# Masked attention over an adjacency matrix: another lead-in, an f16 product of x, and small work on ScalarE

### What is the reference?

```python
def _L0_gnn_ref(xx_anchor, input, adj, weight):
    TEMPERATURE = 0.07
    NEG_PAD = jnp.float32(-2 ** 32 + 1)
    anchor_adj = jnp.einsum('md,de,ne->mn', xx_anchor, weight, input)
    scores = jnp.where(adj > 0, anchor_adj, NEG_PAD)
    atten = jax.nn.softmax(scores / TEMPERATURE, axis=1)
    return atten @ input
x = _layernorm(x + _L0_gnn_ref(x, L0_gnn_input, adj, L0_gnn_weight), axis=-1)
```

### Which lines change?

- TensorE's product of x with the weight becomes three f16 matmuls of halves in place of one f32 matmul; ScalarE and VectorE make the halves (`x_high`, `x_low`, `w_half`).
- In the lead-in TensorE runs matmuls whose result nothing reads (`keep_busy`). Two blocks of k are turned ahead of the first step, two more after two steps, and the later eight come four steps later than before.
- The work on x for the next group (`rows_at`, `x_at`, `q_at`) has other steps; that of group 1 moves from step -3 to 13, from 17 to 19 and from 25 to 23.
- ScalarE takes `even_rows` and the normalization from GpSimd, which computes `shift` for it. The last group's normalization is shared by VectorE and ScalarE.
- GpSimd makes its first mask after the second low part of v, the second after the fourth.
- The transposes by DMA of the first four blocks of rows stand ahead of some loads of adj in the queue.

```diff
-        xT = sb("xT", [P, TILES * P], f32)
+        xT = [sb(f"xT_{h}", [P, TILES * P], f16) for h in ("high", "low")]
...
+        def group_at(t, step, first):
+            return next((g for g in range(1, GROUPS) if t == (48 * g + step if g > 1 else first)), None)
+
+        def rows_at(t):
+            return group_at(t, -51, 13)
+
+        def even_at(t):
+            return group_at(t, -48, 16)
+
         def x_at(t):
-            g = (t + 31) // 48
-            return g if (t + 31) % 48 == 0 and 1 <= g < GROUPS else None
+            return group_at(t, -45, 19)
 
         def q_at(t):
-            g = (t + 23) // 48
-            return g if (t + 23) % 48 == 0 and 1 <= g < GROUPS else None
-
-        def rows_at(t):
-            g = (t + 51) // 48
-            return g if (t + 51) % 48 == 0 and 1 <= g < GROUPS else None
+            return group_at(t, -29, 23)
+
+        def norm_at(t):
+            g, k = divmod(t - 74, 48)
+            return (g, k // 2) if 0 <= g < GROUPS - 1 and k in (0, 2, 4, 6) else None
 
         def late_k_at(t):
-            j = (t + LEAD_IN) // 4
+            j = (t + LEAD_IN - 4) // 4
             return K_EARLY + j if (t + LEAD_IN) % 4 == 0 and 0 <= j < KB - K_EARLY else None
 
...
+            def turned_behind(m):
+
+                return [C for C in range(N_TILES - 8) if m == min(3 * C + 13, 2 * C + 17)]
...
-                load_adj(2 * n)
-                load_adj(2 * n + 1)
-                if n >= 8:
-                    turn_rows(n - 8)
+                for m in (2 * n, 2 * n + 1):
+                    load_adj(m)
+                    for C in turned_behind(m):
+                        turn_rows(C)
             for C in range(N_TILES - 8, N_TILES):
                 turn_rows(C)
             store(GROUPS - 2)
-            for i in range(0, TILES, 2):
-                sp.wait_ge(last_ready, i + 2)
-                to = out[((GROUPS - 1) * TILES + i) * P:((GROUPS - 1) * TILES + i + 2) * P, :]
-                sp.dma_start(to.rearrange("(t p) d -> p t d", p=P), o_sb[:, i:i + 2]).then_inc(stored, 16)
+            last = out[(GROUPS - 1) * TILES * P:, :].rearrange("(t p) d -> p t d", p=P)
+            sp.wait_ge(last_ready, 2)
+            sp.dma_start(last[:, 0:2], o_sb[:, 0:2]).then_inc(stored, 16)
+            sp.wait_ge(out_ready, TILES * (GROUPS - 1) + 2)
+            sp.dma_start(last[:, 2:4], o_sb[:, 2:4]).then_inc(stored, 16)
             sp.wait_ge(stored, 16 * (GROUPS + 1))
 
...
-            def even_rows(g):
-                pool.wait_ge(xres_in[g % X_RING], 16 * (g // X_RING + 1))
-                pool.wait_ge(x_rec_ready, g + 1)
-                if g:
-                    pool.wait_ge(turned, turn_of["x", g - 1] + 1)
-                for i in range(TILES):
-                    last = nc.gpsimd.tensor_scalar(x_even[:, i], x_res[:, g % X_RING, i], x_rec[:, i:i + 1], 1.0,
-                                                   ALU.mult, ALU.mult)
-                last.then_inc(x_even_ready, 1)
-
-            def normalize(g):
-                pool.wait_ge(stats_ready, TILES * (g + 1))
-                wait(pool, stored, 16 * g)
-                steps.done(nc.gpsimd.tensor_scalar(rstd[:], meanvar[:, :, 1], 1.0, EPS, ALU.mult, ALU.add))
-                steps.done(nc.gpsimd.tensor_tensor(rstd[:], rstd[:], half[:], ALU.pow))
-                for i in range(TILES):
-                    nc.gpsimd.tensor_scalar(o_sb[:, i], x_res[:, g % X_RING, i], meanvar[:, i, 0:1], rstd[:, i:i + 1],
-                                            ALU.subtract, ALU.mult).then_inc(out_ready, 1)
-
             def root_variance(g):
                 pool.wait_ge(stats_ready, TILES * (g + 1))
                 steps.done(nc.gpsimd.tensor_scalar(rstd[:], meanvar[:, :, 1], 1.0, EPS, ALU.mult, ALU.add))
-                nc.gpsimd.tensor_tensor(rstd[:], rstd[:], half[:], ALU.pow).then_inc(rstd_ready, 1)
-
-            even_rows(0)
+                steps.done(nc.gpsimd.tensor_tensor(rstd[:], rstd[:], half[:], ALU.pow))
+                steps.done(nc.gpsimd.tensor_tensor(shift[:], meanvar[:, :, 0], rstd[:], ALU.mult))
+                nc.gpsimd.tensor_scalar(shift[:], shift[:], -1.0, 0.0, ALU.mult, ALU.add).then_inc(norm_ready, 1)
+
             for n in range(N_TILES):
-                g, r = divmod(n, THIRDS * TILES)
-                if r == 8 and g + 1 < GROUPS:
-                    even_rows(g + 1)
-                if r == 2 and g >= 2:
-                    normalize(g - 2)
-                if n == 1:
+                if n % (THIRDS * TILES) == 0 and n >= 2 * THIRDS * TILES:
+                    root_variance(n // (THIRDS * TILES) - 2)
+                if n == 0:
+                    pool.wait_ge(v_low, 2)
+                make_mask(2 * n)
+                if n == 0:
                     pool.wait_ge(v_low, K_EARLY)
-                make_mask(2 * n)
                 wait(pool, row_low_ready, n - 5)
                 make_mask(2 * n + 1)
-            normalize(GROUPS - 2)
+            root_variance(GROUPS - 2)
             root_variance(GROUPS - 1)
 
...
-                nc.tensor.matmul(b[:], w_sb[:], xT[:], start=True, stop=True).then_inc(turned, 1)
+                    pe.wait_ge(wlow_set, 1)
+                nc.tensor.matmul(b[:], w_half[0][:], xT[0][:], start=True, stop=False)
+                nc.tensor.matmul(b[:], w_half[0][:], xT[1][:], start=False, stop=False)
...
+            def keep_busy(count):
+
+                for _ in range(count):
+                    nc.tensor.matmul(O[:], ident16[:], qT[0][:, 0], start=True, stop=True)
+
             pe.wait_ge(ident_ready, 1)
             turn_magnitudes(1)
             spread_powers(1)
             turn_x(0)
             product_of_x(0)
+            pe.wait_ge(ident16_ready, 1)
+            pe.wait_ge(qhigh_set, 1)
+            keep_busy(6)
             turn_magnitudes(2)
+            keep_busy(3)
             spread_powers(2)
-            pe.wait_ge(ident16_ready, 1)
-            for j in range(K_EARLY):
-                turn_k(j)
+            keep_busy(6)
+            turn_k(0)
+            turn_k(1)
             for t in range(FIRST, LAST):
+                if t == FIRST + 2:
+                    turn_k(2)
+                    turn_k(3)
+                if FIRST + 4 < t <= 0 and t % 4 == 0:
+                    keep_busy(4)
...
+            def even_rows(g):
+                act.wait_ge(xres_in[g % X_RING], 16 * (g // X_RING + 1))
+                act.wait_ge(x_rec_ready, g + 1)
+                if g:
+                    act.wait_ge(turned, turn_of["x", g - 1] + 1)
+                for i in range(TILES):
+                    last = nc.scalar.activation(x_even[:, i], x_res[:, g % X_RING, i], ACT.Copy, scale=x_rec[:, i:i + 1])
+                last.then_inc(x_even_ready, 1)
+
+            def normalize(g, i):
+                act.wait_ge(norm_ready, g + 1)
+                wait(act, stored, 16 * g)
+                nc.scalar.activation(o_sb[:, i], x_res[:, g % X_RING, i], ACT.Identity, bias=shift[:, i:i + 1],
+                                     scale=rstd[:, i:i + 1]).then_inc(out_ready, 1)
+
+            def x_high(g):
                 act.wait_ge(turned, turn_of["x", g] + 1)
                 if g:
                     act.wait_ge(turned, turn_of["q", g - 1] + 1)
-                nc.scalar.copy(xT[:], bank("x", g)[:]).then_inc(xT_ready, 1)
+                nc.scalar.activation(xT[0][:], bank("x", g)[:], ACT.Copy, scale=X_SHIFT).then_inc(xhigh_set, 1)
 
...
 -                nc.scalar.activation(qT[0][:, g % 2], bank("q", g)[:], ACT.Copy, scale=q_scale[:]).then_inc(qhigh_set, 1)
+                nc.scalar.activation(qT[0][:, g % 2], bank("q", g)[:], ACT.Copy, scale=Q_SHIFT).then_inc(qhigh_set, 1)
 
...
-            copy_xT(0)
+            even_rows(0)
+            x_high(0)
             act.wait_ge(scales_ready, 1)
+            nc.scalar.activation(w_half[0][:], w_sb[:], ACT.Copy, scale=w_scale[:]).then_inc(whigh_set, 1)
             q_high(0)
             act.wait_ge(scales_ready, 2)
             for j in range(K_EARLY):
                 v_high_part(j)
             copy_k(1)
-            v_high_part(K_EARLY)
             copy_k(3)
...
+                if even_at(t) is not None:
+                    even_rows(even_at(t))
+                if norm_at(t) is not None:
+                    normalize(*norm_at(t))
+            normalize(GROUPS - 1, 2)
+            normalize(GROUPS - 1, 3)
 
...
+            def x_low(g):
+                dve.wait_ge(xhigh_set, g + 1)
+                if g:
+                    dve.wait_ge(turned, turn_of["q", g - 1] + 1)
+                nc.vector.scalar_tensor_tensor(out=xT[1][:], in0=bank("x", g)[:], scalar=X_SHIFT, in1=xT[0][:],
+                                               op0=ALU.mult, op1=ALU.subtract).then_inc(xlow_set, 1)
...
+                if U == 1 and i >= 1:
+                    dve.wait_ge(v_low, 4 * (i - 1) + 2 * part + 2)
...
-                dve.wait_ge(rstd_ready, 1)
+            def normalize_last(tiles):
```

(55 more changed lines are left out.)

### What does the profiler show before the change?

The page is one execution under the profiler, slowest core; times in us unless marked ns, Lnnn a source line. Parts: engine busy times, 40 slices in busy tenths (PEclk is TensorE's granted clock), DMA queues, the critical chain, the costliest instruction groups (busy, mean ns, idle before and its releaser), DMA issues.

```text
span 964.7 us, 15722 instructions
## 1 busy us (share of the span) xinstructions
PE 924.5 (96%) x4926; PEld 508.1 (53%) x4926; DVE 875.0 (91%) x1641; ACT 650.5 (67%) x827; POOL 709.8 (74%) x699
## 2 busy tenths in 40 slices
PE   2789999999999999999999999999999999999995
PEld 1345555555555555555555555555555555555553
DVE  6898899899899899999999999989989989989985
ACT  2676766667666776766776766777666766667772
POOL 2998676976877877877787787687697687787620
PEclk9989999999999999999999999999999999999998
DMA  9699999999999999999999999999999999999953
GB/s 296 195 231 252 264 264 265 237 251 260 237 257 269 242 272 251 253 260 269 258 257 258 259 271 247 253 258 271 268 238 252 268 246 273 264 239 260 201 95 66
DMA packets 360131, 237.03 MB, mean 246 GB/s; under 512 B 304624, under 2 KB 323184, under 8 KB 360048
## 3 DMA queue, kind: packets, MB, share of 16 engines
q1 hardware_dynamic: 360048, 236.03, 101.3%
HBM read 157.35 MB, written 3.15 MB: 166 GB/s over the span
## 4 chain that ended last, share of the span: by engine, by line
PE 77%; DVE 13%; issue 7%; ACT 2%; DMA 0%; DVEq 0%; POOL 0%; POOLq 0%; ACTq 0%; SPq 0%
PE O L429 11%; PE O L431 11%; PE O L430 11%; PE S L411 10%; PE S L413 10%; PE S L412 10%; PE T L388 10%; DVE scores L621 5%; DVE rows L656 3%; DVE acc L671 1%; PE T L395 1%; PE T L369 1%; ACT scores L489 1%; DVE v_low L595 1%; DVE x_res L699 1%
## 5 line engine op out<-in xcount | busy, mean ns | idle before, releaser
L287 POOL TENSOR_SCALAR mask<-adj_sb 128x1024 bf16<-128x1024 int32 x288 | 327.9, 1139 | 179.5 <-DVE rows L656 152.5
L489 ACT ACTIVATE scores<-scores,nbias,e_row 128x2048 f32<-128x2048 f32 x144 | 301.6, 2094 | 149.9 <-DVE nbias L631 149.9
L289 POOL TENSOR_SCALAR mask<-mask 128x1024 bf16<-128x1024 bf16 x288 | 314.5, 1092 | 23.9
L646 DVE SCALAR_TENSOR_TENSOR pT<-T,pT 128x512 f16<-128x512 f32 x288 | 197.6, 686 | 52.5 <-ACT pT L502 47.1
L411 PE MATMUL S<-kT,qT_high 128*128 128x512 f16 x576 | 220.4, 383 | 1.9 <-DVE half_peak L621 1.8
L412 PE MATMUL S<-kT,qT_high 128*128 128x512 f16 x576 | 220.1, 382 | 0.0
L413 PE MATMUL S<-kT,qT_low 128*128 128x512 f16 x576 | 219.8, 382 | 0.0
L429 PE MATMUL O<-pT,v_high 128*128 128x512 f16 x576 | 218.3, 379 | 0.9 <-DVE pT L646 0.6
L431 PE MATMUL O<-pT,v_low 128*128 128x512 f16 x576 | 218.3, 379 | 0.0
L430 PE MATMUL O<-pT,v_high 128*128 128x512 f16 x576 | 218.3, 379 | 0.0
L502 ACT ACTIVATE pT<-T 128x512 f16<-128x512 f32 x288 | 168.3, 584 | 58.9 <-PE T L388 58.9
(11 more groups left out here) (77 smaller groups left out, 587.9 us busy)
## 6 DMA issues: line engine op xcount, KB each, us to landing
adj_sb<-in_adj_dram SPq DMA_DIRECT2D x288, 512.0 KB, 5.0
x_res<-in_x_dram SPq DMA_DIRECT2D x12, 256.0 KB, 3.4
out_dram<-o_sb SPq DMA_DIRECT2D x11, 256.0 KB, 3.3
scores<-in_L_gnn_input_dram SPq DMA_DIRECT2D x3, 768.0 KB, 7.6
pT<-rows SPq DMA_TRANSPOSE x144, 6.9
scores<-in_L_gnn_input_dram SPq DMA_DIRECT2D x1, 512.0 KB, 8.2
scores<-in_L_gnn_input_dram SPq DMA_DIRECT2D x1, 256.0 KB, 6.5
out_dram<-o_sb SPq DMA_DIRECT2D x2, 128.0 KB, 1.8
```

Source lines behind the costliest of these rows:

```text
L287: nc.gpsimd.tensor_scalar(half_mask, adj_sb[:, m % ADJ_RING], 1.0, 0.0, ALU.min, ALU.max).then_inc(clamped, 1)
L289: nc.gpsimd.tensor_scalar(half_mask, half_mask, BIG, -BIG, ALU.mult, ALU.add).then_inc(mask_ready, 1)
L489: nc.scalar.activation(p, p, ACT.Exp, bias=nbias[:, U % 2, i:i + 1], scale=e_row[:, U // THIRDS % 2, i:i + 1], accum_out=sums[:, U % 3, i: ...
```

### What were the times without the change?

| | before |
|---|---|
| time, median of 3 runs (lowest to highest) | 966.67 us (965.46 to 967.34) |
| time of the profiled execution | 966.53 us |
| span of the profiled execution | 964.7 us |
| TensorE (PE) busy | 924.5 us, 96% of the span |
| VectorE (DVE) busy | 875.0 us, 91% |
| GpSimd (POOL) busy | 709.8 us, 74% |
| ScalarE (ACT) busy | 650.5 us, 67% |
| mean granted TensorE clock | 0.994 |

### What was predicted before the run?

TensorE was taken to set the end from 60 us on, with VectorE busier from 40 to 60 us. Gains of 3.0, 3, 1.4 and 2.3 us, 9.7 less 1.5 of costs, gave 8.2 us: 958.5 us, range 954.5 to 963.0.

### Did it help?

Change in run time: -1.1%.

| | before | after |
|---|---|---|
| time, median (lowest to highest) | 966.65 us (965.46 to 967.34) | 955.93 us (955.57 to 957.04) |
| ratio, with its 95% interval | | 0.9892 (0.9875 to 0.9909) |
| span of the profiled execution | 964.7 us | 955.3 us |

The kernel became 10.7 us faster. The kernel before took 966.65 to 968.24 us beside the different runs of this study, so kernels are compared by their ratios to it.

What follows compares the result with a forecast made beforehand.

Steps and rivals of the forecast that it cites:

- small work moved to ScalarE changes nothing: From 60 us on: TensorE, busy 299.22 of 300 us between 200 and 500 us, hides other engines' work; no gain by itself.
- what the f16 product saves on TensorE: Full stretch: three f16 matmuls cost 0.65 us against about 0.86 for each product of x; eleven groups return 2.3 us.
- The three gains of the lead-in: Before 60 us: row powers moved (3.0 us), first scores earlier (3 us), higher granted clock (about 1.4 us).
- The first: Lead-in, 49.17 to 52.22 us: row powers leave the chain for step 13, where TensorE sets the pace; 3.0 us gained.
- The second: Lead-in, first scores: only two turned blocks needed, and unread matmuls should have raised the clock; an estimated 3 us gained.
- The third: Lead-in, 40 to 60 us: clock of 1.00 instead of 0.87 in 12.38 busy us of TensorE returns about 1.4 us.
- taken for harmless: From 60 us on: transposes ahead in the queue should change nothing by themselves while TensorE stays full.
- the way to the other side: Lead-in: later masks make VectorE wait for GpSimd at every pair, x_low delays it too; about 970 us, slower 0.06.
- The tail: End of the kernel: gains half of a normalization and loses two small GpSimd operations; nothing in sum.

### Why was the prediction right, and which of its steps were not?

The forecast of 958.5 us (954.5 to 963.0) was met by 955.93 us, but in good part by luck. It expected 5.9 us from the lead-in (before about 90 us) and 2.3 us from the full stretch, in which TensorE sets the pace; the profiles show 3.0 and 7.0 us, so 2.9 us too much there and 4.7 us too little here nearly cancelled. These figures are leads: how much earlier the same mask addition of VectorE starts than in the kernel before.

**The main cause.** In the full stretch TensorE was thought to be limited by itself alone, and it was not quite. Once a group (four tiles of 128 rows of x) it lost 0.51 us (0.37 + 0.14) waiting for the half peak, a running maximum that VectorE's mask addition leaves, and the product of x took 0.85 us. After the change it loses nothing, and the product takes 0.65 us: 0.71 us by these three, 0.72 us by the lead, and 7.0 us from the end of the lead-in to the last mask addition. That is the larger part of the 10.0 us of lead there; the other 3.0 us come from the lead-in.

**The step by which small work moved to ScalarE changes nothing, because it is hidden behind a full TensorE, failed.** The argument was that TensorE is busy 299.22 of 300 us. A busy share that near to full hides small stalls, all the more as matmuls' ends are modelled and cover part of a gap: the gap of 0.37 us appears as 0.20 us idle. The chain of waits (which work released which, followed back from the end) would have shown it: in the kernel before it leaves TensorE for VectorE once a group from 200 to 500 us, but the forecast used the chain up to 75 us only. With the scaling of x and the normalization on GpSimd again at the new steps the kernel took 961.23 us, a ratio of 0.9925 instead of 0.9892, and the groups gained 0.27 us instead of 0.72. The way there is roundabout: GpSimd, delayed by that work, makes masks at the moment at which VectorE works off its small operations, which then take 0.66 and 0.69 us instead of 0.15 and 0.23, and a mask addition some 8 us later, which frees a bank for TensorE, comes too late. The Trainium skill (SBUF — State Buffer, Who interferes with whom) says that a VectorE instruction with two inputs in SBUF, or in a mode that uses two ports, and a GpSimd instruction that reads SBUF exclude each other for the whole instruction. The traces here agree: in the kernel before the two stretched operations end with the mask, to 0.03 us.

**The steps were not priced at all, and were the dearest part.** By the steps are meant the places in the program at which the work on x for the next group stands. The prediction counted what the f16 product saves on TensorE, and the trace bears that out (2.3 us for eleven groups; 0.20 us each is 2.2). It did not ask where VectorE finds time for `x_low` in a group. With the turn and product of x at their old steps, and all else as changed, the kernel took 967.73 us, a ratio of 1.0016 to the kernel before: TensorE lost 1.24 us a group, because ScalarE copies the product with v (O) at that very step, VectorE waits 0.62 us for the high half, needs 0.69 us for the low half, and reaches the next mask addition late. So the f16 product would have cost time without the move. Whether the move and ScalarE alone, with the f32 product kept, would have given the 0.51 us a group was not run.

**The three gains of the lead-in did not add up.** The first (the row powers of the next group of x, moved off the chain of the lead-in, 3.0 us) was there at the ninth mask addition, 6.67 us ahead where the one before it was 3.28 ahead, and gone at the seventeenth, 2.21 us ahead. With the row powers back at their early step the kernel took 957.65 us, a ratio of 0.9908 (0.9893 to 0.9923) against 0.9892 (0.9875 to 0.9909), and its profile agrees with the changed kernel's within 0.2 us from the seventeenth addition on; a loss of 1.7 us is thus neither shown nor excluded. The prediction expected only 1 us of it to come back, since it took step 13 for one at which TensorE sets the pace; from 60 to 80 us, where the row powers now stand (72.5 us), VectorE was in fact busy 19.83 of 20 us and TensorE 18.41. The second (first scores earlier, 3 us) came: 3.74 us at the first addition. But it does not last by itself: with all first blocks of k turned ahead of the first step again, the first addition was 4.5 us later and the end of the lead-in only 0.9 us, at a ratio of 0.9888. The third (clock, 1.4 us; 12.38 us at 0.87 are 10.77 at 1.00, so 1.6 by its own numbers) was an error of kind: the granted clock did rise from 0.87 to 1.00 in 40 to 60 us, but TensorE was not what was waited for. Without the unread matmuls it was 0.91, and the ratio was 0.9896, the same within its uncertainty.

**What holds up the end of the lead-in was taken for harmless, or for the way to the other side.** It is the queue of transposes by DMA, which turn half of the probabilities. They stand behind loads of adj, which wait for room, which GpSimd's masks make. With the first four transposes at their old places the kernel took 962.39 us, a ratio of 0.9943, and TensorE stood still for 8 us from 53.7 us on; so the new places are worth 5 us, where the prediction had given them nothing. That the masks start later was seen as the strongest risk. By the profile it did cost something, though not by VectorE waiting for masks: with the first two masks as early as before the change the lead at the end of the lead-in was 4.7 us instead of 3.0 (2.8 to 3.3 in the runs with the same lead-in); the ratio was 0.9874 (0.9858 to 0.9890), too near to 0.9892 to show it in the time. Why about half of the hoped-for 5.9 us did not come is thereby settled in part; how the rest divides between the queue and VectorE, which has no idle time above 0.1 us from 36.1 to 86 us, was not separated further.

**The tail** was expected at nothing and cost 0.5 us: two GpSimd operations that make `shift` stand between the root and the normalization (0.5 us), and sharing the normalization between two engines saved nothing: from its start to the end of the span it is 3.4 us, as before.

### What carries over to other kernels?

When two versions do the same work in the same order, compare the start of the n-th instruction of one kind in both: the lead then shows where a gain is made, where it is lost again and what one group is worth, which busy shares of 99.7% do not. Before moving work to an engine with time to spare, ask what its neighbour does in that step, not what its mean share is. And where a queue mixes transfers that wait for different engines, look at what stands ahead of the one that the slowest chain needs.

### What did the runs show of the hardware that was not expected?

An operation on 128 x 4 numbers, 0.15 us by itself on VectorE, took 0.66 us in the kernel before and 1.01 us with the small work back on GpSimd at the old steps, as long as the mask beside it still ran. Issuing one transpose by DMA (two tiles of 512 columns in two halves) kept its queue for 3.6 to 4.9 us in the stretches shown, against 1.05 us for two loads of adj of 512 KB in the same queue (at 81.36 us in the changed kernel); the one issued at 76.44 us landed 8.4 us later. And the clock held at 1.00 by unread matmuls, against 0.91 without, was worth nothing that could be measured while VectorE and the queue set the pace.
